# Where VectorE places and counts a block of source nodes in a two-layer graph network, with two sets of 16-bit marks

### Which function is being tuned?

```python
def _L0_gnn_ref(node_features, edge_index, edge_attr_tensor, node_attr_scalar_raw, W1, W2, W3, W4, Wm, bm, Wu, bu):
    row, col = (edge_index[0], edge_index[1])
    tp = fctp_messages(node_features[col], edge_attr_tensor, W1, W2, W3, W4)
    messages = tp @ Wm + bm
    agg = jax.ops.segment_sum(messages, row, num_segments=N_NODES)
    upd = jnp.concatenate([node_features, agg], axis=-1) @ Wu + bu
    return node_features + upd

edge_index = jnp.stack([src, dst])
x = _layernorm(x + _L0_gnn_ref(x, edge_index, edge_attr_32, ...), axis=-1)
x = _layernorm(x + _L1_gnn_ref(x, node_vec1, src, dst, edge_attr_4, edge_attr_10, ...), axis=-1)
```

### What was edited?

The marks, the counts and the ties exist twice and are used by blocks in turn; the marks are stored in bfloat16 instead of float32 (they are 0 or 1). The tally no longer waits for the placing of the block before it, only for that of two blocks before. Between the builds of a chunk, the tally stays behind the second, and the placing moves from behind the first to behind the third.

```diff
-        hot, count = sb("r_hot", [P, FAST_BLOCKS, CHUNK]), sb("r_count", [P, FAST_BLOCKS])
-        ties, tied = sb("r_ties", [P, CHUNK, CHUNK]), sb("r_tied", [P, CHUNK])
+        hots = [sb(f"r_hot{k}", [P, FAST_BLOCKS, CHUNK], BF16) for k in range(2)]
+        counts = [sb(f"r_count{k}", [P, FAST_BLOCKS]) for k in range(2)]
+        ties, tied_of = sb("r_ties", [P, CHUNK, CHUNK]), [sb(f"r_tied{k}", [P, CHUNK]) for k in range(2)]
...
-                    pe.matmul(p_rank[:, 0:FAST_BLOCKS], v.before[:], count[:], start=True, stop=False)
+                    pe.matmul(p_rank[:, 0:FAST_BLOCKS], v.before[:], counts[b % 2][:], start=True, stop=False)
...
+                    hot, count, tied = hots[b % 2], counts[b % 2], tied_of[b % 2]
                     if b:
-                        dve.wait_ge(rank_chain, b * 5)
+                        dve.wait_ge(tie_chain, b * 7)
+                    if b >= 2:
+                        dve.wait_ge(rank_chain, (b - 1) * 7)
                     chain = Chain(dve, tie_chain, b * 7)
...
                     k = b % 2
+                    hot, count, tied = hots[k], counts[k], tied_of[k]
                     chain = Chain(dve, rank_chain, b * 7)
...
                 def between(i, h):
-                    if h == 0:
-                        settle_places(i + RANK_LEAD - 1)
                     if h == 1:
                         tally(i + RANK_LEAD)
+                    if h == 2:
+                        settle_places(i + RANK_LEAD - 1)
                     if h == 3 and i in side:
                         side[i]()
```

### What does the profiler show before the change?

One profiled execution on the slowest core, in us unless ns is written; L12 is line 12 of the kernel. 1 busy time (PEld: TensorE's weight loads), 2 busy tenths in 40 slices (PEclk: granted clock), 3 DMA queues, 4 the chain that ended last, 5 costly groups with the idle time before them and its releaser, 6 DMA issues. The chain is left out here.

```text
span 2644.2 us, 51523 instructions
## 1 busy us (share of the span) xinstructions
PE 2424.1 (92%) x15408; PEld 2131.0 (81%) x15408; DVE 1880.2 (71%) x5408; ACT 1114.1 (42%) x2570; POOL 1570.2 (59%) x1677
## 2 busy tenths in 40 slices
PE   6999999999999999997999996999899989999997
PEld 3777777777777777776999996888898888888886
DVE  7677667667667767774777775777777777777766
ACT  4665666666666666663222221222222222222222
POOL 3666666666666666666000003777777777777775
PEclk8999999999999999998999997999999999999999
DMA  7998999999988988984888885333343343333332
GB/s 266 312 319 291 325 316 315 324 315 306 300 289 283 293 297 287 291 292 142 292 280 280 279 284 156 87 86 86 84 102 85 87 99 87 84 88 99 87 84 71
DMA packets 417284, 558.62 MB, mean 211 GB/s; under 512 B 73425, under 2 KB 354880, under 8 KB 404549
## 3 DMA queue, kind: packets, MB, share of 16 engines
q10 hardware_dynamic: 209680, 257.30, 29.3%
q1 hardware_dynamic: 128694, 158.27, 18.8%
q0 software_dynamic: 78640, 139.64, 18.7%
HBM read 326.92 MB, written 228.11 MB: 210 GB/s over the span
## 5 line engine op out<-in xcount | busy, mean ns | idle before, releaser
L465 POOL DMA_INDIRECT placed<-message,slots_now x784 | 762.8, 973 | 455.0 <-ACT message L652 279.1
L1557 POOL DMA_INDIRECT f_y<-y_table,b_rec x782 | 760.9, 973 | 254.9 <-issue 180.4
L558 PEld LDWEIGHTS g_bank<-quad_ring,front_work 128*128 128x128 f32 x4704 | 660.0, 190 | 169.4 <-issue 166.8
L558 PE MATMUL g_bank<-quad_ring,front_work 128*128 x4704 | 734.3, 306 | 61.0 <-issue 51.2
L852 DVE SCALAR_TENSOR_TENSOR front_work<-g_bank,quarter_node,front_work 128x512 f32<-128x512 f32 x588 | 404.5, 743 | 114.4 <-issue 68.9
L1761 PE MATMUL e_bank<-f_msg,f_hot 128*126 128x160 f32 x1564 | 349.3, 305 | 24.6 <-DVE f_msg L1640 23.1
L641 ACT COPY front_work<-front_work 32x512 f32<-32x512 f32 x588 | 362.4, 616 | 13.8 <-DMA front_work<-in_e_t 3.0
L1766 PE MATMUL e_bank<-f_msg,f_hot 128*126 128x160 f32 x1564 | 321.9, 308 | 50.3 <-DVE f_msg L1640 49.8
L1637 DVE TENSOR_TENSOR f_msg<-e_bank,f_y 128x256 f32<-128x256 f32 x391 | 165.1, 422 | 228.4 <-issue 191.2
L1750 PE MATMUL e_bank<-fc,b_hidden 100*128 100x192 f32 x1564 | 321.5, 327 | 0.0
L1850 ACT COPY block_sums<-e_bank 126x320 f32<-126x320 f32 x196 | 83.3, 425 | 553.0 <-PE e_bank L1761 547.9
(11 more groups left out here) (252 smaller groups left out, 3094.9 us busy)
## 6 DMA issues: line engine op xcount, KB each, us to landing
products<-g ACTq DMA_DIRECT2D x49, 2560.0 KB, 9.7
quad_ring<-products ACTq DMA_DIRECT2D x98, 1280.0 KB
big<-placed SPq DMA_DIRECT2D x48, 1458.0 KB, 7.3
b_lengths<-length_parts SPq DMA_DIRECT2D x294, 60.0 KB
placed<-zeros SPq DMA_DIRECT2D x24, 648.0 KB, 5.3
front_work<-in_e_t SPq DMA_DIRECT2D x196, 64.0 KB
placed<-message,slots_now POOLq DMA_INDIRECT x784, 3.9
f_y<-y_table,b_rec POOLq DMA_INDIRECT x782
```

What stands on the lines that cost most here:

```text
L465: pool.indirect_dma_start(v.placed[:, :], bass.IndirectOffsetOnAxis(slots_now[tile // SET % SLOT_SETS][:, tile % SET:tile % SET + 1], 0), ...
L558: pe.matmul(bank_now[:, n * D:n * D + D], spread[batch % SPREADS][:, j, q * P:q * P + P], ring[:, bass.ds(slot + j, 1), :].rearrange("p a ...
L1557: pool.indirect_dma_start(f_y[:, at, :], None, v.y_table[:, :], bass.IndirectOffsetOnAxis(b_rec[d % LOAD_RING][:, b % LOADED, 2 * c + n, 0 ...
```

### How long did it take before?

| | |
|---|---|
| median of 3 runs | 2641.92 us (2639.78 to 2647.09) |
| the profiled execution | 2645.93 us, span 2644.2 us |
| TensorE matmul busy | 2424.1 us, 92% of the span |
| VectorE busy | 1880.2 us, 71% |
| GpSimd busy | 1570.2 us, 59% |
| ScalarE busy | 1114.1 us, 42% |
| granted TensorE clock, mean | 0.983 |

### What was expected?

TensorE was taken to set the pace in the first stage, about 1,240 of 2,644 us. Half of the 50 us in its gaps was credited: 2642 less 24 is 2618 us, between 2586 and 2650.

### What happened to the run time?

Run time stayed within half a per cent, up by 0.29%.

The changed kernel takes 2650.80 us as the median of 42 runs (2640.79 to 2659.73), beside 2643.25 us (2637.27 to 2652.02, 42 runs) for the kernel before. The ratio is 1.0029, with a 95% interval of 1.0022 to 1.0035. It is slower by some 7.6 us, where 2618 us was forecast, between 2586 and 2650. The profiled executions lie further apart than the medians (spans 2656.9 and 2644.2 us), so one trace can't be read to the last microsecond.

The account below looks back on a forecast made before the run.

Parts of the forecast that it names:

- the worth of the gap: First stage, TensorE: if the gap hangs on VectorE's late build, about 47 chunks give back 1.07 us each, 50 us.
- half of 50 us: First stage: credit for the gaps, as both causes stand close and DMA can take part back; 2642 less 24 us.
- its words loaded behind the first unit: First stage, rival: the gap is TensorE's own, so nothing is won; no separate chance given.
- Its 5.12 us wait for the ranks: VectorE before the second build: the 5.12 us wait goes, worth something only through TensorE.
- the compare and the count kept their times, and the pick: VectorE's marks keep 784 elements: the same 0.96, 0.97 and 1.50 us for compare, count and pick.
- The way to the slower side that the prediction named: Late pick or placing before the fourth build: index broadcast waits 0.5 us in 47 chunks, 2665 us; slower overall 0.13.
- let DMA traffic take back part of a gain: First stage: DMA, busy 0.95 up to 700 us and 0.89 after, can take back part of the 50 us.

### Why was the prediction wrong?

The main cause of the loss is the move of the placing. With it undone and everything else of the change kept, the kernel took 0.9996 of the time before (0.9986 to 1.0006). The change itself took 1.0029 and 1.0027, and two variants of the new order, with float32 marks and with placing and tally swapped, 1.0033 and 1.0015.

The step that failed was the worth of the gap. The prediction saw one idle microsecond of TensorE in each chunk, ending 0.91 us after VectorE's late build began, and credited half of 50 us in case the one hung on the other. It did not. After the change the build began 8 us ahead of the gap and the gap stayed, 1.03 us in the chunk shown. It belongs to TensorE's own load of words into registers: that load took 3.7 us once a chunk, before and after, while the 2.56 MB store of products had just been issued. With the store issued two pairs later such a load took 1.07 us, only three of them took over 3 us in place of 47, and TensorE's idle time of this kind fell from 48.6 to 1.6 us. (That kernel was slower as a whole, by 2.5%, because the store then held up the reload of the ring of products.) The prediction named this rival ("its words loaded behind the first unit") and should have given it more: a gap of nearly the same length in every chunk (before the change 1.04 to 1.10 us in 41 of 47), with no releaser in the profile, speaks for an engine's own latency. Engines locked to one period keep fixed distances from one another without any cause between them.

What VectorE would do was read rightly. Its 5.12 us wait for the ranks went, the compare and the count kept their times, and the pick took 1.565 us on average for 1.495. The second build ended 7 us earlier against the products' store, and the three waits of TensorE for VectorE, 2.9 us in all, disappeared. The way to the slower side that the prediction named, an index broadcast held up by a late fourth build, did not occur: no wait for VectorE is left.

What the sum lacked is what an earlier build sets off: it let DMA traffic take back part of a gain, and had no term for a loss by it. SyncE's loads of edge features and node columns wait for builds. The features went out 8.9 and 15.6 us behind the products' store and now go out 1.7 and 9.8 us behind it, in the time in which the second half of the ring (the buffer of products that each chunk reloads in two halves) is being loaded. That half is needed with almost nothing to spare: in the kernel before TensorE already waited 7.2 us for the ring. After the change it waited 13.7 and 11.0 us in two traces, against 7.2 and 4.4 us in two traces of the old order. The growth is all at the one half in ten for which SyncE loads 240 KB of products besides, a load that moved from 6.7 us behind the ring load to 0.1 to 0.4 us behind it: 11.0 and 9.1 us there, against 4.2 and 2.0. And in both traces of the changed kernel three of these waits were followed by a stretch of 3.4 us at half the granted clock, each worth some 1.5 us; the old order had one such stretch in each.

The account comes near the loss of single traces. TensorE's idle time in the stage, gaps without a releaser and all waits, sums to 66.3 and 62.9 us in the changed kernel and to 60.1 and 57.2 us in the old order, and two more slow stretches are an estimated 3 us. That is 9.2 us for the first pair of traces, where the stage ended 11.3 us later, and 8.7 us for the second, where it ended 9.2 us later. The medians differ by 7.6 us.

How far this is shown: that the move of the placing costs, and that it costs in the first stage, is shown. That it does so through the time of loads is shown in part: moving only the node columns' load 6 us forward in the old kernel took 1.0022 (1.0013 to 1.0031). That the loss passes through the waits for the ring is supported by the traces of the new order (10.7 to 13.7 us, leaving out those with held loads or a moved store), but the trace of the early columns, with 6.8 us, doesn't show it; the stage isn't longer in that trace either. Which of SyncE's loads does it, the features, the columns or the 240 KB, is open: no run moved the features or the 240 KB alone. Two attempts to hold the loads back in the new order failed to win anything (1.0031 and 1.0071), with 16.4 and 21.4 us of waits for the ring; both made ScalarE wait 31.5 and 40.1 us for features, so they neither confirm nor refute. With placing and tally swapped the kernel lost only half, and its trace none in this stage: it had the longer waits for the ring (10.7 us) but no slow stretch. Why is open.

The 16-bit marks are cleared: float32 marks in the new order took 1.0033. The scatters that a compare stretches don't set the loss: the swapped order had the most of them and the least loss.

### What carries over to other kernels?

When an engine off the critical path is made earlier, list what waits for it, above all loads, and look at what they will meet; here one load issued 6 us earlier took 0.2% more, some 6 us, where the removed waits had summed to 3 us. Look at the rare case too: the waits that grew were at one ring half in ten, and an average over chunks hides it. Before an idle gap is priced as another engine's doing, look at the sequencer's own register loads and ask whether the gap's length varies. An experiment that holds a load back needs a look at who consumes it: a second wait can hide the first.

### What did the runs show of the hardware?

- A load of a few words from SBUF into TensorE's registers took 0.33 to 3.9 us before and after the change. It took 3.7 us in the median where it fell 3 us behind the issue of a 2.56 MB store (3.5 to 3.9 us in 45 chunks of each trace), and 1.07 us in the chunk shown with the store moved away.
- In both traces of the changed kernel TensorE's granted clock fell to 0.50 for 3.4 us three times between 80 and 1,225 us, each time at a wait for the ring (of 2.5, 1.75 and 3.5 us in one, 2.0, 2.1 and 2.8 us in the other). A wait of 1.77 us at 829 us was not followed by such a stretch.
- The features' load that SyncE issued 1.7 us behind that store moved almost nothing until 8 us behind it (0 to 5 KB in each 2 us, then 90 KB), although it is on another queue. The Trainium skill, "DMA: Bandwidth & Descriptors", section "Queues, rings and completion order", says that an engine goes round its queues and switches only at the end of a packet. In the trace the store is in pieces of 20,480 bytes that took 0.8 us each, by estimate eight of them on each of 16 engines. That the small load stood for most of the store's time fits if such a packet holds most of an engine's eight pieces; no run here varied them.
- A scatter of GpSimd that started together with a VectorE compare took 1.8 us instead of 0.97. The compare reads two operands in SBUF, and float32 or bfloat16 output made no difference (34 and 35 long scatters). The Trainium skill, "SBUF — State Buffer", section "Who interferes with whom", states that a VectorE instruction with two SBUF inputs contends with a GpSimd instruction that reads SBUF; this agrees if the scatter's reading of its slot numbers in SBUF counts as one, which no run here separates. Started 0.1 us ahead of the compare a scatter kept its 0.97 us.
